# The end of a delta attention by tiles of 128 tokens, with the layer norm behind it in two parts

**Profiler page.** How to read it: one execution, slowest core, us unless ns; L and a number is a source line. 1 busy time by engine, 2 the same in 40 slices (tenths; PEclk the granted TensorE clock), 3 DMA queues, 4 the chain that set the end, 5 groups by cost and what they waited for, 6 DMA issues and landing times.

```text
span 611.1 us, 10514 instructions
## 1 busy us (share of the span) xinstructions
PE 557.0 (91%) x3988; PEld 446.2 (73%) x3988; DVE 351.0 (57%) x720; ACT 255.0 (42%) x475; POOL 126.3 (21%) x159
## 2 busy tenths in 40 slices
PE   5999999399889999999999979898989899999996
PEld 4646654276778788888888863566845688999996
DVE  3353347888853745445545566331267646978775
ACT  3242347656412345544554331331154522455551
POOL 3000000578730235444545300000120000000000
PEclk9999999699996899999999998999999988999998
DMA  8978814000101022233222204978000000777860
GB/s 336 439 292 374 338 54 108 34 1 2 53 2 54 0 87 83 74 100 103 82 75 100 69 1 159 428 289 346 1 1 1 1 1 9 261 238 256 268 207 35
DMA packets 16129, 81.95 MB, mean 134 GB/s; under 512 B 5976, under 2 KB 5984, under 8 KB 11488
## 3 DMA queue, kind: packets, MB, share of 16 engines
q1 hardware_dynamic: 16096, 81.49, 36.2%
HBM read 79.88 MB, written 1.61 MB: 133 GB/s over the span
## 4 chain that ended last, share of the span: by engine, by line
PE 54%; issue 19%; DVE 12%; POOL 9%; ACT 3%; DMA 2%; POOLq 0%; SPq 0%; DVEq 0%; ACTq 0%
PE ps L1597 8%; PE ps L2023 6%; PE ps L1632 6%; PE ps L2035 5%; PE ps L1827 4%; PE ps L1743 3%; POOL WG_L L584 3%; POOL WD_L L588 3%; PE ps L1878 2%; PE ps L1772 2%; PE ps L1618 2%; PE ps L2011 2%; PE ps L2001 2%; DVE extra L1175 1%; PE ps L1515 1%
## 5 line engine op out<-in xcount | busy, mean ns | idle before, releaser
L1254 DVE TENSOR_TENSOR big<-ps,big 128x512 f32<-128x512 f32 x34 | 22.2, 686 | 67.2 <-ACT big L869 67.2
L584 POOL TENSOR_TENSOR WG_L<-big,WG_H 128x1024 fp32r<-128x1024 f32 x17 | 40.8, 2400 | 82.7 <-ACT WG_H L856 82.7
L1827 PE MATMUL ps<-XT_H,WG_H 128*128 128x512 f32 x136 | 54.7, 402 | 3.2 <-POOL WG_L L584 2.1
L1827 PE MATMUL ps<-XT_L,WG_H 128*128 128x512 f32 x136 | 53.8, 396 | 0.0
L1827 PE MATMUL ps<-XT_H,WG_L 128*128 128x512 f32 x136 | 53.5, 394 | 0.0
L1743 PE MATMUL ps<-big,ident 128*128 128x128 f32 x240 | 39.0, 306 | 15.0 <-POOL big L566 14.8
L1632 PE MATMUL ps<-CTX_N,big 128*64 128x256 f32 (+1 forms) x416 | 46.9, 381 | 5.9 <-issue 5.2
L1743 PEld LDWEIGHTS ps<-big,ident 128*128 128x128 f32 x240 | 32.1, 199 | 24.5 <-POOL big L566 21.7
L1597 PE MATMUL ps<-CTX_T,big 128*64 128x512 f32 (+1 forms) x256 | 48.0, 525 | 0.0
L1632 PEld LDWEIGHTS ps<-CTX_N,big 128*64 128x64 f32 (+1 forms) x416 | 34.5, 137 | 15.9 <-issue 7.4
L2023 PE MATMUL ps<-big,CTX_T 128*128 128x128 f32 x352 | 42.7, 281 | 0.8 <-DVE big L1444 0.8
(11 more groups left out here) (307 smaller groups left out, 1235.6 us busy)
## 6 DMA issues: line engine op xcount, KB each, us to landing
CTX_T<-in_w_ffn SPq DMA_DIRECT2D x22, 1024.0 KB, 5.1
CTX_N<-in_ctx_n SPq DMA_DIRECT2D x5, 3328.0 KB, 12.8
CTX_T<-in_ctx_t SPq DMA_DIRECT2D x5, 3202.0 KB, 13.7
big<-in_w_ffn SPq DMA_DIRECT2D x17, 512.0 KB, 3.7
big<-in_w_ffn SPq DMA_DIRECT2D x17, 256.0 KB, 2.7
CTX_N<-in_ctx_n SPq DMA_DIRECT2D x1, 2048.0 KB, 9.8
W<-in_w_small SPq DMA_DIRECT2D x1, 2048.0 KB
CTX_N<-in_ctx_n SPq DMA_DIRECT2D x1, 1280.0 KB, 12.2
```

Source lines behind the costliest of these rows:

```text
L584: pool.tensor_tensor(WG_L[r], WG[r], WG_H[r].bitcast(F32), ALU.subtract).then_inc(wg_low, 1)
L1254: dve.tensor_tensor(G[:, m], ps[:, 2 * m + 1], G[:, m], ALU.mult).then_inc(h0_done, 1)
L1827: last = pe.matmul(dst, w, x, start=(k == 0), stop=(k == len(terms) - 1))
```

**Starting point.**

| | before |
|---|---|
| median of 3 runs | 612.03 us (611.75 to 613.48) |
| profiled execution | 612.96 us, span 611.1 us |
| mean granted TensorE clock | 0.966 |
| busy: PE / DVE / ACT / POOL | 557.0 / 351.0 / 255.0 / 126.3 us |

**Reference program.**

```python
# _delta_rule gives o, by heads of 16
o = o * jax.lax.rsqrt(jnp.mean(o * o, axis=-1, keepdims=True) + EPS) * o_norm_w
out = o.transpose(0, 2, 1, 3).reshape(b, l, HIDDEN) @ Wo.T
...
x = x + _L0_attn_ref(_layernorm(x, axis=-1), ...)
x = x + _L0_ffn_ref(_layernorm(x, axis=-1), ...)   # gates = x @ gate_w.T; sigmoid; top 8 of 16; experts
```

**Modification.** The outputs, the head norm, the transposes, the projection and the statistics go tile by tile, with one semaphore count for each tile. `UT`'s last eviction moves from ScalarE to VectorE, and the two halves of `U` are turned as each is ready. The query's scale goes into the root as a floor, `sqrt(mean(o*o) + 1e-6 * max(|q|, 1e-6)^2 * 16)`, in place of two later multiplications. Layer norm 2 has a part for tiles 0 to 2 and one for tile 3, and the high and low parts of `XT` go by halves.

```diff
 # weights of expert 1
-                sp.wait_ge(o_ready, 2)
+                sp.wait_ge(o_ready, 3)
 # ScalarE
-                for k in range(2):
-                    act.wait_ge(ut_ready, k + 3)
-                    turned_u(slice(0, P), k)
-                ...
+                act.wait_ge(ut_ready, 3)
+                turned_u(slice(0, P), 0)
+                def squared(i):
+                    act.wait_ge(o_ready, i + 1)
+                    act.activation(OSQ[:, i], ps[:, 2 + i, 0:D], ACT.Square).then_inc(o_sq, 1)
+                def rooted(i):
+                    act.wait_ge(os_v, i + 1)
+                    act.activation(os[:, i], os[:, i], ACT.Sqrt).then_inc(os_a, 1)
+                def turned_output(i):
+                    act.wait_ge(ot_ready, i + 1)
+                    act.activation(OTr[:, :, P * i:P * (i + 1)],
+                                   ps[:, 6 + i % 2, 0:D].rearrange("p (c q) -> p c q", c=DC), ACT.Copy,
+                                   scale=cols[:, C_ON:C_ON + 1]).then_inc(ot_taken, 1)
+                squared(0)
+                rooted(0)
+                if stages > 2:
+                    act.wait_ge(ld_wg[0], 16)
+                    act.activation(WG_H[0], WG[0], ACT.Copy).then_inc(wg_high, 1)
+                squared(1)
+                rooted(1)
+                squared(2)
+                turned_output(0)
+                rooted(2)
+                squared(3)
+                turned_output(1)
+                rooted(3)
+                turned_output(2)
+                turned_output(3)
-                act.wait_ge(o_ready, 2)
-                high_gate(0, 16)
-                norm(2, ACT.Sigmoid)
+                deviation_of(parts_to(2), 0, LASTT)
+                deviation_of(parts_to(2) + 1, LASTT, NT)
+                tables(ACT.Sigmoid)
+                turned_norm(2)
                 act.wait_ge(ln_xt, halves_to(2))
-                act.activation(XT_H, XT[:], ACT.Copy).then_inc(x_high, 1)
+                for c in range(DC):
+                    act.activation(XT_H[:, c], XT[:, c], ACT.Copy).then_inc(x_high, 1)
 # VectorE
+                chain(dve.tensor_scalar(qguard, qn, 1e-6, None, ALU.max))
+                chain(dve.scalar_tensor_tensor(floor, qguard, 1e-6 * HD, qguard, ALU.mult, ALU.mult))
+                dve.wait_ge(ut_ready, 4)
+                dve.tensor_copy(UT.rearrange("p i (h m) -> p m i h", m=HD)[:, 8:16],
+                                ps[:, 1].rearrange("p (m i h) -> p m i h", m=8, i=NT)).then_inc(ut_taken_v, 1)
+                for i in range(NT):
+                    dve.wait_ge(o_sq, i + 1)
+                    chain(dve.reduce_sum(os[:, i], heads(OSQ[:, i]), axis=AX.X))
+                    dve.scalar_tensor_tensor(os[:, i], os[:, i], 1.0 / HD, floor[:, i], ALU.mult,
+                                             ALU.add).then_inc(os_v, 1)
+                    dve.wait_ge(os_a, i + 1)
+                    chain(dve.reciprocal(os[:, i], os[:, i]))
+                    dve.tensor_tensor(heads(ON1[:, i]), heads(ps[:, 2 + i, 0:D]), bcast(os[:, i], [P, H, HD]),
                                       ALU.mult).then_inc(on1_ready, 1)
-                    chain(dve.tensor_tensor(X[:, i], ps[:, i, 0:D], X[:, i], ALU.add))
+                    chain(dve.tensor_tensor(X[:, i], ps[:, 2 + i, D:2 * D], X[:, i], ALU.add))
                     statistics(i)
+                    if i == LASTT - 1:
+                        aggregate(0, LASTT)
-                norm(2)
-                dve.wait_ge(x_high, 1)
-                dve.tensor_tensor(XT_L, XT[:], XT_H.bitcast(F32), ALU.subtract).then_inc(x_low, 1)
+                aggregate(LASTT, NT)
+                normalize_tiles(parts_to(2), 0, LASTT)
+                normalize_tiles(parts_to(2) + 1, LASTT, NT)
+                turned_norm(2)
+                for c in range(DC):
+                    dve.wait_ge(x_high, c + 1)
+                    dve.tensor_tensor(XT_L[:, c], XT[:, c], XT_H[:, c].bitcast(F32), ALU.subtract).then_inc(x_low, 1)
 # TensorE
-                keep_warm(8, 3)
-                turn_u(1, 0, HD)
-                keep_warm(7, 3)
-                pe.wait_ge(ut_taken, 6)
-                for i in range(NT):
-                    outputs(i)
-                keep_warm(9)
-                ...
+                keep_warm(4, 3)
+                turn_u(1, 0, HM)
+                turn_u(1, HM, HD)
+                keep_warm(5, 3)
+                pe.wait_ge(ut_taken, 5)
+                pe.wait_ge(ut_taken_v, 1)
+                outputs(0)
+                outputs(1)
+                outputs(2)
+                turn_output(0)
+                outputs(3)
+                turn_output(1)
+                project(0)
+                turn_output(2)
+                project(1)
+                turn_output(3)
+                project(2)
+                project(3)
```

More of the change, by code:

```diff
@@ L191, in perceiver @@
         raw4 = raw[0].rearrange("p d (c t) -> p c t d", t=CHUNK)
-        qn, qscale, qs2, os = (cut(11528 + 64 * r, NT, H) for r in range(4))
+        qn, qguard, floor, os = (cut(11528 + 64 * r, NT, H) for r in range(4))
         betaT = big[0:H, 11784:11784 + T]
@@ L321, in perceiver @@
             sem(n) for n in ("causal_made", "qm_ready", "kq_ready", "kq_taken"))
+        ut_taken_v = sem("ut_taken_v")
         ut_ready, ut_taken, o_sq, o_ready, os_v, os_a, on1_ready, ot_ready, ot_taken = (
@@ L369, in parts_to @@
         def parts_to(k):
-            return k + 1 + (k > 1)
+            return k + 1 + (k > 1) + (k > 2)
         def halves_to(k):
-            return 2 * parts_to(k)
+            return 2 * (k + 1 + (k > 1))
         def column(at):
@@ new lines, in _, with heads @@
+                chain(dve.scalar_tensor_tensor(floor, qguard, 1e-6 * HD, qguard, ALU.mult, ALU.mult))
+                dve.wait_ge(ut_ready, 4)
+                dve.tensor_copy(UT.rearrange("p i (h m) -> p m i h", m=HD)[:, 8:16],
+                                ps[:, 1].rearrange("p (m i h) -> p m i h", m=8, i=NT)).then_inc(ut_taken_v, 1)
+                def heads(v):
+                    return v.rearrange("p (h m) -> p h m", m=HD)
+                for i in range(NT):
[6 more added lines that the diff above has]
+                    dve.tensor_tensor(heads(ON1[:, i]), heads(ps[:, 2 + i, 0:D]), bcast(os[:, i], [P, H, HD]),
@@ L1223, in _ @@
                                       ALU.mult).then_inc(on1_ready, 1)
-                dve.wait_ge(ot_ready, 2)
-                dve.tensor_scalar(OTr[:, 1], ps[:, 5], cols[:, C_ON:C_ON + 1], None, ALU.mult).then_inc(ot_taken, 1)
                 for i in range(NT):
                     dve.wait_ge(ap_ready, 9 + i)
-                    chain(dve.tensor_tensor(X[:, i], ps[:, i, 0:D], X[:, i], ALU.add))
+                    chain(dve.tensor_tensor(X[:, i], ps[:, 2 + i, D:2 * D], X[:, i], ALU.add))
@@ L1752, in turn_u @@
                     pe.wait_ge(u_first, 1)
-                    for r in range(2):
+                    for r in sorted({first // HM, (end - 1) // HM}):
                         pe.wait_ge(u_done[r], CHUNKS // 2 * (part + 1) - 1)
@@ L1770, in outputs, with turn_output, project @@
                             q = slice(S * half, S * (half + 1))
[L1771 to L1775, removed]
+                            last = pe.matmul(ps[q, 2 + i, HD * h:HD * (h + 1)], AT[i][q, h],
+                                             UT[q, i, HD * h:HD * (h + 1)], start=True, stop=True)
+                    last.then_inc(o_ready, 1)
+                def turn_output(i):
+                    pe.wait_ge(on1_ready, i + 1)
+                    for c in range(DC):
+                        last = pe.transpose(ps[:, 6 + i % 2, P * c:P * (c + 1)], ON1[:, i, P * c:P * (c + 1)], ident[:])
+                    last.then_inc(ot_ready, 1)
+                def project(i):
+                    pe.wait_ge(ot_taken, i + 1)
+                    for c in range(DC):
+                        last = pe.matmul(ps[:, 2 + i, D:2 * D], OTr[:, c, P * i:P * (i + 1)], W[:, AO, c],
+                                         start=(c == 0), stop=(c == DC - 1))
+                    last.then_inc(ap_ready, 1)
                 keep_warm(8, 3)
@@ L1819, in _ @@
                 pe.wait_ge(gt_act, 1)
-                pe.wait_ge(x_low, 1)
+                pe.wait_ge(x_low, 2)
                 pe.sem_inc(d_ready, 3)
```

**Forecast.** TensorE and the chain behind it were taken to set the time where the change acts. Savings of 2.0 - 0.6 + 2.9 + 0.6 = 4.9 us from 612.0 gave 607.1 us, range 604.6 to 610.0.

**Effect.** Faster: a run takes 0.82% less time than it did.

| | before | after |
|---|---|---|
| median of 20 runs | 613.53 us (609.47 to 618.28) | 609.57 us (604.95 to 612.05) |
| ratio of the times | | 0.9918, 95% interval 0.9898 to 0.9938 |
| profiled execution, span | 612.96, 611.1 us | 608.75, 607.0 us |

The ratio is worth 5.0 us of 613.5 (3.8 to 6.3); the medians lie 4.0 us apart and the means (614.0 and 609.2) 4.9, within the same interval. Single executions of either kernel scatter by 7 to 9 us, so the parts of the gain are read from the stages of the traces, and the timed ratios only confirm the largest.

The account below looks back on a forecast made before the run.

Parts of the forecast that it names:

- The tail gives 2.9 us: From the outputs' end to the last statistics: three tiles' norms lie under the outputs, 10.2 us becomes 7.3, minus 2.9.
- Ahead of the outputs 2.0 us go: Between last reduction and outputs: one half of turning U (1.07 of 2.14 us) and one eviction leave the path.
- One pair of transposes between the outputs costs 0.6 us: In the outputs nothing shrinks; one pair of transposes put between them adds an estimated 0.6 us at a lowered clock.
- Splitting norm 2 gives 0.6 us: Behind the last statistics: splitting norm 2 and the high and low parts turns 6.1 into about 5.5 us.
- The experts are moved, not changed: Expert matmuls behind the change start earlier by the sum, 4.9 us, and are themselves unchanged.
- The sum of 4.9 us: Whole change: 2.0 - 0.6 + 2.9 + 0.6 us saved ahead of the experts.
- The time forecast, 607.1 us: Whole kernel: 612.0 - 4.9 us, range 604.6 to 610.0, chance 0.85 of faster.
- The way to slower: Projection (plus 2.3 us) and first expert (plus 3) at half clock, queue stalls about 2, ending at 614.4; slower: chance 0.06.

**Why the time fell by 5 us, and which steps of the prediction held.**

The main cause is the overlap of tiles in the tail of the delta attention. From the end of the output matmuls to the end of the last statistics the kernel needed 10.20 us before and 6.91 after. With only this part changed (and the query's scale as a floor in the root, which belongs to it), the kernel took 0.995 of the time before (0.9923 to 0.9976), 3.1 us. With only the order by tiles put back to pairs, it took 0.9984 (0.995 to 1.0017), 4.0 us more than the whole change at 0.9918; the floor stayed in, and the tail took 10.49 us, so the floor is not the cause. Its mechanism is seen in VectorE's busy time under the outputs, 5.25 us for 0.88: squares, sums, roots and products of the first three tiles are done while TensorE still makes outputs, and after the last output TensorE is busy throughout the 6.91 us.

The size of this part is less sure than its sign. The TensorE clock falls in the outputs and comes back behind them, at another place in each execution, so outputs and tail have to be taken together: 18.19 us after, and 17.93 to 18.23 in all four kernels that go by tiles, for 21.16 before and 19.60 with the pairs put back. In that last execution the clock in the outputs was 0.81, for 0.66 and 0.68 before and after, and the trace shows 1.4 us up to the first expert matmul where the timed runs show 4.0.

- *The tail gives 2.9 us: 3.7 us of TensorE at half clock, 2.6 at full and 1.0 for the last addition and statistics, 7.3 in place of 10.2.* It gave 3.3: 2.97 us at a clock of 0.50, 2.76 at 1.00 and 1.18 behind the last projection. The half clock ended sooner than was taken, in the second tile's projection: 1.91 us for the first tile, 1.24 for the second, 0.95 each for the last two.
- *Ahead of the outputs 2.0 us go: half of a turning, that is of the transposition of the recurrence's result `U` (1.07), and one eviction, the copy of a turned bank out of PSUM (1.0).* It was 1.34 us, and the eviction was not on the path: with it put back on ScalarE alone, the outputs started 2.73 us behind the last reduction of the recurrence, for 2.75 in the changed kernel. In the kernel before, both evictions (2.02 us from 178.15) were done at 180.17, 0.6 us ahead of the outputs at 180.77. What TensorE had in front of its outputs was its own work. In both traces it goes without a wait from the recurrence's last products through warming products, turning and warming products to the outputs. The turning takes 2.14 us before and 2.09 after; the warming takes 3.78 us before (1.95 and 1.83) and 2.44 after (1.06 and 1.38). By the two traces these 1.34 us are the gain; the earlier turning, which starts 0.66 us ahead of the end of the last reduction instead of 0.26 behind it, made room for it. How much fewer warming products would give with the turning as it was, was not tried.
- *One pair of transposes between the outputs costs 0.6 us.* The pair takes 0.69 us. The outputs' stretch grew by 0.32 us in the profiled executions (10.96 to 11.28), as the clock's mean was 0.68 in it for 0.66.
- *Splitting norm 2 gives 0.6 us, as routing matmuls and sigmoid stay behind it.* It gave 0.56: 6.10 to 5.54. With the norm put back alone, the way from the last statistics to the routing matmuls was 3.71 us for 3.18; the whole stage took 7.21 us there, as the clock fell in the routing matmuls of that execution.
- *The experts are moved, not changed.* The first expert matmul came 4.96 us earlier in the span (203.07 for 208.03), the first weighted additions 4.9 (219.01 for 223.90), the statistics behind all experts 4.2 (354.70 for 358.86), and the end 4.1. So 0.8 us went inside the expert loop in this pair of executions; the timed ratio, worth 5.0 us, does not show the loss, and what it comes from was not tried.
- *The sum of 4.9 us* met the 4.87 us of the traces between the last reduction and the first expert matmul and the 5.0 us of the timed runs, but partly by luck: a front that was put 0.7 too high was made up for by the tail (0.4) and the transposes (0.3). The time forecast, 607.1 us, was counted from 612.0 us, the median of three runs; over twenty runs the kernel before took 613.5, and the changed one 609.6.
- *The way to slower: the whole projection at half clock without warming (2.3 us), the first expert at half throughout (3), stalls in the queues (2).* The clock did not stay at half: it came back 2.97 us into the tail, where the tiles' own projections stand in the warming's place. Even with norm 2 in one piece, where two tiles' projections ran at 1.91 us each, the tail was 7.77 us. What the missing warming can cost is seen in the kernel before: leaving out its nine products made the tail 2.2 us longer. The first 7.5 us of the experts have a mean clock of 0.77 before and after. The prices were loose: 2.6 us at full clock would be 2.6 more at half, and 7.47 us at 0.77 would be 11.5 at 0.50, 4.0 more. No run singles out stalls in the queues; the 0.8 us above stay unexplained.

**What to carry to other kernels.**

Where a chain of small steps over two engines follows a long run of matmuls, cut it by tiles and let all but the last tile's chain lie under that run; what stays is one chain and the matmuls that nothing can hide. Before counting an eviction as on the path, look at what the next matmul really waited for: an eviction that ended 0.6 us ahead of it, with filler in between, gave nothing when it was moved. Filler matmuls may pay for themselves in the clock of what follows (2.2 us in the tail here), but where TensorE never waits they lie on the path: ahead of the outputs, by the two traces, 1.34 us of them left out were 1.34 us gained. In the tail they were dropped where real work took their place.

**What the runs showed of the hardware.**

A VectorE instruction of 0.17 us took 1.70 us beside a GpSimd one. The timeline after, VectorE and GpSimd in the outputs:

```profile
183.74 2.35 POOL L585 TENSOR_TENSOR WG_L<-big,WG_H 128x1024 fp32r<-128x1024 f32 x1 [9.39 <-ACT WG_H L862]
183.96 0.42 DVE L1236 TENSOR_REDUCE big<-big 128x16 f32<-128x256 f32 x1 [0.50 <-ACT big L846]
184.41 1.70 DVE L1237 SCALAR_TENSOR_TENSOR big<-big 128x16 f32<-128x16 f32 x1
...
187.47 0.17 DVE L1237 SCALAR_TENSOR_TENSOR big<-big 128x16 f32<-128x16 f32 x1
```

The long one ends at 186.11, with GpSimd's subtraction (186.09); the reduction just ahead of it, with one input, kept its 0.42 us. The change causes this by taking the high part of the first weights forward, and it cost nothing, since the second tile's transposes came only at 190.55. The Trainium skill's page "SBUF — State Buffer", section "Who interferes with whom", says that a VectorE instruction with two SBUF inputs contends with a GpSimd instruction that reads SBUF, and calls the port pair that the two share "an exclusive lock". The trace agrees: 1.70 us for 0.17, with two inputs, and 0.42 us unchanged with one. The kernels with only the tail by tiles, with the eviction put back on ScalarE and with norm 2 in one piece show 1.70 or 1.71 us at the same place.

The granted clock falls from 1.00 to 0.50 (from 2.4 to 1.2 GHz) in the outputs, although TensorE is busy in all of them with 64 x 64 x 16 matmuls. In the seven kernels' traces it fell 3.5 to 5.7 us behind the first output, so that the outputs' mean was anything from 0.66 to 0.81: the same 256 products took 9.11 us at 0.81 and 10.96 at 0.66. In the kernel before it was back 13.8 us behind the first output, within the nine warming products; without these it came back only 20.5 us behind, in the projection. What makes it fall there was not tried.

An eviction with a strided destination took 1.01 to 1.06 us on ScalarE and 1.04 on VectorE for 128 x 512; with a contiguous one the same size takes 0.60 and 0.69 us (the turned `XT`). No run changed the stride alone.
